# A graph layer on one core: receivers loaded first, a ring of eight for the counting, a handover by buffers, and scores in the drain

### What is the reference?

```python
# x: 50000 x 256; 12500 edges (src, dst sorted), each with 64 features and a weight
xn = layernorm(x)
cut = 0.5 * (cos(edge_weight * pi / 5) + 1) * (edge_weight < 5)
msgs = embed_table[node_type][src] * ((edge_attr @ W_dist + b_dist) * cut[:, None])
agg = segment_sum(msgs, dst, 50000)
gnn = concat([xn, agg], 1) @ W_comb + b_comb
q, k, v = split(rmsnorm(xn) * g_pre @ w_qkv)       # 4 heads of 32
context = softmax(k over all nodes) @ v            # with 4 memory columns
mix = rmsnorm(context @ softmax(q)  @ w_out + b_out) * g_out + xn-residual
x1 = x + gnn + mix
score = layernorm(x1) @ wr + br
sel = the 24999 rows of highest score
x2 = x1; x2[sel] += ffn(layernorm(x1)[sel]) * score[sel]
```

### Which lines change?

The receivers (`dst`) are loaded ahead of everything else, with a semaphore of their own; VectorE converts them and builds the one-hot pairs in a ring of eight in place of four, and the work on edge weights, the other casts and one clearing move behind the counting. The bias row for the table follows the edges, ScalarE's cosine follows the weights' preparation, and the clearing of the edge features follows the constants. Between the sweeps the semaphore `stage_a_done` goes: loads wait for the last normalised block, keys and sums; gathers wait for the last scatter; TensorE waits for the matrix. Constants of the selection are computed ahead of the last step of the first sweep. Scores and their parameters of 92 blocks are computed in two of the last steps of the second sweep, the rest behind it.

```diff
-        hot_p = la(4, P, dt=BF16)
-        hot_c = la(4, COLS, dt=BF16)
+        hot_p = la(8, P, dt=BF16)
+        hot_c = la(8, COLS, dt=BF16)
...
-            sp.dma_start(fill, a["L0_gnn_b_comb"].rearrange("(o n) -> o n", o=1).to_broadcast([P, C])).then_inc(fill_in, 16)
-            sp.wait_ge(pool_init, 4)
...
-            for k, name in enumerate(("dst", "src")):
+            for k, (name, landed) in enumerate((("dst", dst_in), ("src", edges_in))):
+                sp.wait_ge(pool_init, 1 + 2 * k)
...
+            sp.dma_start(fill, a["L0_gnn_b_comb"].rearrange("(o n) -> o n", o=1).to_broadcast([P, C])).then_inc(fill_in, 16)
             load(st_qkv, a["L0_mix_w_qkv"].rearrange("(k p) n -> p k n", p=P))
...
-            sp.wait_ge(stage_a_done, 1)
+            sp.wait_ge(normed, NB)
+            sp.wait_ge(keys_ready, NB)
+            sp.wait_ge(sums_ready, NB)
             for k in range(4):
                 sp.wait_ge(xs_stored[k], 16 * len(range(k, NB, 4)))
...
             pool.wait_ge(added, 16 * NT)
-            pool.wait_ge(stage_a_done, 1)
...
             sc.preload_act_table(ACT.Sin)
-            act.wait_ge(angle_ready, 1)
-            sc.activation(cut2, cut2, ACT.Sin).then_inc(cos_ready, 1)
             act.wait_ge(fill_in, 16)
             act.dma_start(agg_tab.rearrange("(p r) c -> p r c", p=P), fill.unsqueeze(1).to_broadcast([P, TABLE // P, C])).then_inc(table_filled, 16)
-
-            sc.preload_act_table_set("natural_log_exp_and_others")
             act.wait_ge(weights_in, 16 * N_WEIGHTS)
...
+            act.wait_ge(angle_ready, 1)
+            sc.activation(cut2, cut2, ACT.Sin).then_inc(cos_ready, 1)
+            sc.preload_act_table_set("natural_log_exp_and_others")
             act.wait_ge(slots_ready, 1)
...
+            SCORED = (NB - 6) * J
+
+            def scores(lo, hi, rows=P):
+
+                chain(v.scalar_tensor_tensor(t_cmp[0:rows, lo:hi], stat2[0:rows, lo:hi, 0], wr_sum[0:rows, 0:1], dot2[0:rows, lo:hi], ALU.mult, ALU.subtract))
+                chain(v.tensor_tensor(t_cmp[0:rows, lo:hi], t_cmp[0:rows, lo:hi], stat2[0:rows, lo:hi, 1], ALU.mult))
+                chain(v.tensor_scalar(w_all[0:rows, lo:hi], t_cmp[0:rows, lo:hi], -1.0, br_c[0:rows, 0:1], ALU.mult, ALU.add))
+
+            def parameters(lo, hi):
+
+                r = stat2[:, lo:hi, 1]
+                chain(v.tensor_scalar(t_cmp3[:, 0, lo:hi], r, 1.0, None, ALU.add))
+                chain(v.reciprocal(t_cmp3[:, 1, lo:hi], t_cmp3[:, 0, lo:hi]))
+                v.tensor_copy(stat2[:, lo:hi, 2], w_all[:, lo:hi])
+                return v.tensor_tensor(r, r, t_cmp3[:, 1, lo:hi], ALU.mult)
...
-            dve.wait_ge(edges_in, 96)
+            dve.wait_ge(dst_in, 32)
...
+            PEEL_E = 8 + NT % 8
+            for t in range(PEEL_E):
+                hot(t, t % 8, t - 7)
+            with dve.Fori(0, (NT - PEEL_E) // 8) as i:
+                for k in range(8):
+                    hot(i * 8 + (PEEL_E + k), (PEEL_E + k) % 8, i * 8 + (PEEL_E + k - 7))
+            v.memset(stat2[:], 0.0)
+            dve.wait_ge(edges_in, 64)
...
             def step_a(s):
+                if s.i is None and s.base == NB + 2:
+                    selection_constants()
...
-            v.tensor_tensor(g_g[:], g_f[:], gout_r[:], ALU.mult)
-            selection_constants()
+            v.tensor_tensor(g_g[:], g_f[:], gout_r[:], ALU.mult).then_inc(g_ready, 1)
...
-            v.tensor_copy(small[:, 5:6], small[:, 4:5]).then_inc(stage_a_done, 1)
...
+                if s.i is None and s.base == NB + 2:
+                    scores(0, SCORED)
+                if s.i is None and s.base == NB + 3:
+                    parameters(0, SCORED)
...
-            chain(v.scalar_tensor_tensor(t_cmp, mean, wr_sum[:, 0:1], dot2[:], ALU.mult, ALU.subtract))
-            chain(v.tensor_tensor(t_cmp, t_cmp, r, ALU.mult))
-            v.tensor_scalar(w_all[:, 0:COLS - J], t_cmp[:, 0:COLS - J], -1.0, br_c[:, 0:1], ALU.mult, ALU.add)
...
+            scores(SCORED, COLS - J)
+            scores(COLS - J, COLS, TAIL)
...
-            pe.wait_ge(stage_a_done, 1)
+            pe.wait_ge(contrib_ready, NT)
+            pe.wait_ge(g_ready, 2)
```

More of the change, by code:

```diff
@@ L303, in graph_layer @@
         rel_v = lt(COLS)
-        t_rr = lt(COLS)
         hot_d = lt(COLS, 2, REL, dt=F16)
@@ L340, in graph_layer @@
         edges_in = sem("edges_in")
+        dst_in = sem("dst_in")
         table_filled = sem("table_filled")
@@ L396, in graph_layer @@
         added = sem("added")
-        stage_a_done = sem("stage_a_done")
         g_step = sem("g_step")
@@ L499, in load @@
                 sp.dma_start(dst, src, allow_slow_non_contiguous=spread).then_inc(weights_in, 16)
-            sp.dma_start(fill, a["L0_gnn_b_comb"].rearrange("(o n) -> o n", o=1).to_broadcast([P, C])).then_inc(fill_in, 16)
-            sp.wait_ge(pool_init, 4)
             n_full = FULL_LANES * NT
-            for k, name in enumerate(("dst", "src")):
-                sp.dma_start(ends[0:FULL_LANES, k], a[name][0:n_full].rearrange("(p t) -> p t", t=NT)).then_inc(edges_in, 16)
-                sp.dma_start(ends[FULL_LANES:FULL_LANES + 1, k, 0:LAST_LANE], a[name][n_full:E].rearrange("(p t) -> p t", p=1)).then_inc(edges_in, 16)
+            for k, (name, landed) in enumerate((("dst", dst_in), ("src", edges_in))):
+                sp.wait_ge(pool_init, 1 + 2 * k)
+                sp.dma_start(ends[0:FULL_LANES, k], a[name][0:n_full].rearrange("(p t) -> p t", t=NT)).then_inc(landed, 16)
+                sp.dma_start(ends[FULL_LANES:FULL_LANES + 1, k, 0:LAST_LANE], a[name][n_full:E].rearrange("(p t) -> p t", p=1)).then_inc(landed, 16)
             sp.dma_start(cut[0:FULL_LANES, :], a["edge_weight"][0:n_full].rearrange("(p t) -> p t", t=NT)).then_inc(edges_in, 16)
             sp.dma_start(cut[FULL_LANES:FULL_LANES + 1, 0:LAST_LANE], a["edge_weight"][n_full:E].rearrange("(p t) -> p t", p=1)).then_inc(edges_in, 16)
+            sp.dma_start(fill, a["L0_gnn_b_comb"].rearrange("(o n) -> o n", o=1).to_broadcast([P, C])).then_inc(fill_in, 16)
             load(st_qkv, a["L0_mix_w_qkv"].rearrange("(k p) n -> p k n", p=P))
@@ L526, in _ @@
             part112 = FULL_LANES // 16 * 16
+            sp.wait_ge(pool_init, 4)
             load(attr[0:part112], a["edge_attr_64"][0:part112 * NT, :].rearrange("(p t) c -> p t c", t=NT))
@@ L585, in _ @@
             g.iota(ends[:, 1], pattern=[[0, NT]], base=0, channel_multiplier=0).then_inc(pool_init, 1)
-            g.memset(attr, 0.0).then_inc(pool_init, 1)
             g.iota(iota_c[:], pattern=[[1, iota_c.shape[1]]], base=0, channel_multiplier=0, allow_small_or_imprecise_dtypes=True)
@@ L602, in _ @@
                             compare_op=ALU.is_ge, fill=0.0, base=DH - 1, pattern=[[DH, HEADS], [0, DH]], channel_multiplier=-1).then_inc(constants_ready, 1)
+            g.memset(attr, 0.0).then_inc(pool_init, 1)
             pool.wait_ge(weights_in, 16 * N_WEIGHTS)
@@ L955, in _, with hot @@
             v.memset(acc, 0.0)
-            v.memset(xr, 1.0)
+            v.memset(xr[:, :, :, C:C + 4], 1.0)
             v.memset(rms[:], 0.0)
-            v.memset(stat2[:], 0.0)
             chain(v.memset(dot2[:], 0.0))
             dve.wait_ge(constants_ready, 3)
-            dve.wait_ge(edges_in, 96)
+            dve.wait_ge(dst_in, 32)
+            v.tensor_scalar(ei[:, 0], ends[:, 0], 2, 127, ALU.logical_shift_right, ALU.bitwise_and)
+            v.tensor_scalar(ei[:, 1], ends[:, 0], 9, 2, ALU.logical_shift_right, ALU.logical_shift_left)
+            chain(v.tensor_scalar(ei[:, 2], ends[:, 0], 3, None, ALU.bitwise_and))
+            chain(v.tensor_tensor(ei[:, 1], ei[:, 1], ei[:, 2], ALU.bitwise_or))
+            v.tensor_copy(dst_p, ei[:, 0])
+            chain(v.tensor_copy(dst_c, ei[:, 1]))
+            def hot(t, k, used):
+                wait(dve, hot_used, used)
+                v.tensor_scalar(hot_p[:, k], iota_h[:, 0:P], dst_p[:, bass.ds(t, 1)], None, ALU.is_equal)
+                v.tensor_scalar(hot_c[:, k], iota_h[:, 0:COLS], dst_c[:, bass.ds(t, 1)], None, ALU.is_equal).then_inc(hot_ready, 1)
+            PEEL_E = 8 + NT % 8
[6 more added lines that the diff above has]
+            dve.wait_ge(edges_in, 64)
             chain(v.tensor_scalar(cut2, cut, -1.0, None, ALU.mult))
@@ L966, in _ @@
             v.tensor_scalar(cut2, cut2, float(np.pi) / 2, None, ALU.add).then_inc(angle_ready, 1)
[L967 to L970, removed]
             v.tensor_copy(dst_f, ends[:, 0])
-            v.tensor_copy(dst_p, ei[:, 0])
-            chain(v.tensor_copy(dst_c, ei[:, 1]))
             v.tensor_copy(ident_b[:], ident[:])
-            chain(v.tensor_scalar(ei[:, 0], ends[:, 0], 0xFF00, None, ALU.bitwise_and))
+            v.tensor_scalar(ei[:, 0], ends[:, 0], 0xFF00, None, ALU.bitwise_and)
             chain(v.tensor_scalar(ei[:, 1], ends[:, 0], 0xFF, None, ALU.bitwise_and))
@@ L978, in _ @@
             chain(v.tensor_copy(dst_hl[:, 1], ei[:, 1]))
-            def hot(t, k, used):
```

(21 more changed lines are left out.)

### What did one profiled run look like?

The page is one execution under the profiler, slowest core; times in us unless marked ns, Lnnn a source line. Parts: engine busy times, 40 slices in busy tenths (PEclk is TensorE's granted clock), DMA queues, the critical chain, the costliest instruction groups (busy, mean ns, idle before and its releaser), DMA issues.

```text
span 2849.1 us, 72047 instructions
## 1 busy us (share of the span) xinstructions
PE 2567.0 (90%) x18109; PEld 1934.0 (68%) x18109; DVE 2221.4 (78%) x7573; ACT 1543.7 (54%) x4197; POOL 1817.4 (64%) x1496
## 2 busy tenths in 40 slices
PE   6499999999969999999999912799999999999997
PEld 1277777777758888888888712466666666666665
DVE  7488888888859999999999977567667676676673
ACT  0277777777728888888888830233233232332331
POOL 1266666666658888888888611465665666656653
PEclk9899999999989999999999955899999999999999
DMA  8866666666569999999999802222322323223221
GB/s 263 89 191 193 187 194 191 186 192 195 170 157 235 255 255 251 255 253 253 256 252 255 224 27 22 62 75 71 78 76 70 79 75 75 75 72 80 74 72 47
DMA packets 322338, 433.11 MB, mean 152 GB/s; under 512 B 165517, under 2 KB 243662, under 8 KB 322142
## 3 DMA queue, kind: packets, MB, share of 16 engines
q1 hardware_dynamic: 190270, 290.12, 34.0%
q0 software_dynamic: 106624, 128.86, 23.1%
q10 hardware_dynamic: 25376, 13.31, 2.6%
HBM read 251.42 MB, written 155.23 MB: 143 GB/s over the span
## 4 chain that ended last, share of the span: by engine, by line
PE 56%; DVE 17%; issue 10%; DMA 6%; ACT 6%; DVEq 2%; POOL 2%; SPq 0%; ACTq 0%; POOLq 0%
PE bank L1457 51%; DVE area L1212 3%; ACT area L850 3%; PE bank L1515 3%; DVE area L1191 2%; DMA area<-area 2%; DMA area<-agg_tab,idx_b 2%; DVE area L1201 2%; PE bank L1499 2%; POOL area L660 1%; DMA layer_out<-area 1%; DMA slot_tab<-area 1%; DVE area L1272 1%; DVE area L1301 1%; ACT area L754 1%
## 5 line engine op out<-in xcount | busy, mean ns | idle before, releaser
L660 POOL DMA_INDIRECT area<-agg_tab,idx_b x392 | 616.7, 1573 | 120.5 <-issue 105.2
L875 ACT ACTIVATE area<-bank,b_c 128x512 f32<-128x512 f32 x392 | 269.4, 687 | 718.8 <-PE bank L1457 718.8
L1457 PE MATMUL bank<-area,w_s 128*128 128x512 bf16 x2352 | 519.3, 381 | 37.2 <-DMA area<-area 35.5
L1457 PE MATMUL bank<-w_s,area 128*128 128x256 bf16 x4704 | 521.4, 273 | 0.0
L1457 PEld LDWEIGHTS bank<-w_s,area 128*128 128x128 bf16 x4704 | 459.4, 98 | 64.4
L691 POOL DMA_INDIRECT area<-layer_out,area x196 | 206.6, 1054 | 396.3 <-issue 226.7
L1457 PEld LDWEIGHTS bank<-area,w_s 128*128 128x128 bf16 x2352 | 227.1, 98 | 317.9 <-issue 42.6
L1457 PE MATMUL bank<-area 128*128 128x257 f32 (+5 forms) x1693 | 293.9, 346 | 59.9 <-DVE area L984 28.0
L1457 PEld LDWEIGHTS bank<-area 128*128 128x128 f32 (+4 forms) x1693 | 218.5, 168 | 119.1 <-DVE area L984 41.2
L1457 PE MATMUL bank<-wc_s,area 128*128 128x256 bf16 (+1 forms) x2352 | 275.7, 274 | 13.8 <-DVE area L1191 13.7
L1405 DVE TENSOR_TENSOR area<-area 128x512 bf16<-128x512 f32 x392 | 271.5, 693 | 13.5
(11 more groups left out here) (301 smaller groups left out, 4976.9 us busy)
## 6 DMA issues: line engine op xcount, KB each, us to landing
area<-in_x SPq DMA_DIRECT2D x194, 512.0 KB, 4.8
xs_tab<-area SPq DMA_DIRECT2D x98, 512.0 KB, 3.2
area<-xs_tab SPq DMA_DIRECT2D x98, 512.0 KB, 7.7
layer_out<-area SPq DMA_DIRECT2D x97, 512.0 KB
agg_tab<-area ACTq DMA_DIRECT2D x1, 12800.0 KB, 59.2
area<-agg_tab,idx_b POOLq DMA_INDIRECT x392, 6.9
area<-layer_out,area POOLq DMA_INDIRECT x196
area<-row_tab,area POOLq DMA_INDIRECT x196
```

What stands on the lines that cost most here:

```text
L660: g.indirect_dma_start(x_r[:, k, j], None, agg_tab, bass.IndirectOffsetOnAxis(ap=idx_b[:, k, j:j + 1], axis=0), bounds_check=TABLE - 1, co ...
L875: sc.activation(h_f[:, m % 4], psum[2 + m % 4][:], ACT.Gelu_apprx_tanh, bias=b1_c[:, m:m + 1]).then_inc(h_act, 1)
L1457: return t_.matmul(o, lhs, rhs, start=first, stop=last)
```

### How fast was the old version?

| what | before |
| --- | --- |
| time, median of three | 2852.22 us |
| profiled execution: time, span | 2851.14 us, 2849.1 us |
| TensorE busy, VectorE, ScalarE, GpSimd | 90%, 78%, 54%, 64% |
| first key matmul of the first sweep on the chain | 123.38 us |
| fill of the table issued on ScalarE's queue | 17.55 us |
| slot store issued on the same queue | 78.90 us |
| GpSimd gathers of the second sweep (L660, 392): busy, idle ahead of them, of that issue | 616.7, 120.5, 105.2 us |

### What was expected?

Stages run in sequence, so time taken out at their handovers moves everything behind, unless another wait closes the gap. Start 8, handover 9.5 and drain 2 sum to 19.5 us, so 2832 us, in 2824 to 2841.

### What happened to the run time?

The edit saved 0.85% of the run time.

The changed kernel took 2827.81 us (median of four runs, 2826.46 to 2833.30) against 2852.15 us before: a ratio of 0.9915, 95% interval 0.9902 to 0.9927, or 24.3 us less.

What follows compares the result with a forecast made beforehand.

Steps and rivals of the forecast that it cites:

- the start: Start of the kernel: slot store begins when the table fill ends near 71 us; 8 us won, 15 if not behind it.
- the handover: Handover to the second sweep: loads at about 796.5 us, gathers near 801 or 803; 8 to 10.8 us kept, likeliest 9.5.
- the drain: Drain behind the second sweep: scores' three wide steps took 2.2 us, short ones stay; with the smaller parameter step, 2 us.
- The first part: Start: the slot store, issued at 78.90 us before, could be issued about 15 us earlier.
- The second part: Start: the slot store stands behind the table fill in the same ScalarE queue and starts at its end near 71 us.
- The third part: Start: from the table fill's end near 71 us, the slot store needs its 35.40 us.
- the 7 that the prediction set aside: Start: slot store standing behind the table fill leaves 8 us won, in place of 15 if it need not.
- The ring of eight: Counting at the start: halves the loop turns, which cost roughly 0.5 us each; another 5 us earlier.
- TensorE starts only 2 or 3 us earlier: Handover: TensorE's start in the second sweep gains only 2 or 3 us, but the gathers were later than it.
- the scores' three wide steps: Drain: the scores that began at 1660.68 us took 2.2 us in three wide steps; short ones stay.
- the parameters, which the prediction held for a remainder: Drain: the smaller parameter step, counted together with the scores' 2.2 us steps as 2 us.

### Why was the prediction right in its total and wrong in three of its steps?

The forecast was 2832 us, from 8 us at the start, 9.5 at the handover and 2 in the drain; 2827.81 us were measured, inside its range of 2824 to 2841 and 4.2 us below its point, since the start and the drain were both put too low. The main cause of the 24 us is that two waits end earlier: the slot gathers that open the first sweep begin 13.4 us earlier (101.66 in place of 115.10 us), and the table gathers that open the second sweep follow the last sums 9.0 us sooner (6.15 in place of 15.14 us). With the start alone put back, the slot gather came 11.7 to 13.2 us later than in kernels run beside it; with the handover alone put back, the total rose by 9.0 us against the changed kernel's ratio. Both sweeps kept their length to within 4 us in every profiled execution (679.07 to 681.77 and 813.91 to 817.56 us), so what is won ahead of them is passed on.

**The start: the term was too small (8 us forecast, 13.4 measured; 11.7 to 13.2 in runs side by side).** The prediction took the store to be ready 15 us earlier, to begin when the fill of the table ends near 71 us, and to need its 35.40 us from there. The first part nearly held: the store was issued 13.8 us earlier. The second part held as a mechanism: the store waits for the fill. The windows of the changed kernel (span, busy times by engine, granted clock, DMA share, GB/s) show the fill's stream gone soon after 70 us:

```profile
66.00:70.00 4.00, 0.00 (x0) 0.00 (x0) 3.79 (x16) 0.00 (x0) 0.89 (x1) 0.50 1.07 372
70.00:74.00 4.00, 0.00 (x0) 0.00 (x0) 3.40 (x18) 1.96 (x6) 0.33 (x1) 0.50 1.16 72
74.00:78.00 4.00, 3.18 (x13) 2.57 (x13) 2.00 (x13) 1.66 (x6) 0.00 (x0) 0.50 1.93 6
78.00:82.00 4.00, 2.77 (x7) 0.95 (x7) 1.32 (x3) 2.40 (x7) 0.00 (x0) 0.50 1.92 5
```

From 74 us on, all that moves is a few GB/s at a DMA share of nearly two: the store's small pieces. With the fill held back by 29 us, the store landed 12.2 us later though it was issued at the same time.

The third part failed: the store did not need 35.40 us from the fill's end. The fill landed at 74.9 and not near 71, and the whole 35.40 us behind that would have left a gain of 4 us; but the store landed at 100.86, 26 us behind the fill. The counts of DMA packets show why. The fill moves in packets of 1 KB and the store in 12,544 pieces of 16 bytes, together nearly all of the 25,376 packets of ScalarE's queue. From 65.1 to 68 us not one packet under 512 B moved; from the store's issue to the fill's landing (65.11 to 74.87 us) it was 4,248, a third of the store. With the fill held back, it was at most 875 by its landing (64.80 to 81.13 us). In that order:

```profile
DMA packets 1097, 1.12 MB, mean 387 GB/s; under 512 B 0, under 2 KB 1097, under 8 KB 1097
```

```profile
DMA packets 6258, 2.13 MB, mean 218 GB/s; under 512 B 4248, under 2 KB 6258, under 8 KB 6258
```

```profile
DMA packets 6205, 5.47 MB, mean 335 GB/s; under 512 B 875, under 2 KB 6205, under 8 KB 6205
```

So the store's pieces begin as the fill's stream runs dry, from 68 us on, and not when its last part lands. On the chip where several kernels ran side by side the store took 31.53 us with no fill in its way and 32.56 to 34.59 us when issued nine to ten microseconds ahead of the fill's landing; in the first pair it was 35.40 and 35.75. So the fill's tail cost at most 3 us and not the 7 that the prediction set aside. The Trainium skill's "DMA: Bandwidth & Descriptors", section "Queues, rings and completion order", says that a copy issued by ScalarE is split over up to 16 rings, one on each DMA engine, that each engine takes the descriptors of a ring in their order, and that completion is not in order for one issuing engine. The trace agrees with the order: none of the store's pieces moved while the fill was in full stream, from 65.1 to 68 us. How the two copies were split over the engines no run here shows.

Three smaller things were inside the 13.8 us by which the store was issued earlier. The ring of eight did what was said: a turn of eight tiles took 3.84 us where two turns of four took 4.31 (2.15 each). One more edit belongs here: VectorE clears 128x64 elements at its start (0.11 us) where it cleared 128x4160 (3.52 us), so that it is free when the receivers land. And about 3.4 us of the earlier start were lost to a collision that the prediction didn't see. The timeline of the changed kernel (start us, us, engine, line, operation):

```profile
4.09 5.32 POOL L604 MEMSET area<- 128x6272 f32 x1
...
5.91 3.57 DVE L976 TENSOR_SCALAR area<-area 128x98 int32<-128x98 int32 x1 [3.10 <-DMA area<-in_dst]
...
9.45 0.19 DVE L978 TENSOR_SCALAR area<-area 128x98 int32<-128x98 int32 x1
```

The same conversion took 0.20 us before. It was stretched to 3.57 us, to the end of GpSimd's clearing of the edge features at 9.41, which the change moved to just this place. The Trainium skill's "SBUF — State Buffer", section "Who interferes with whom", says that GpSimd and VectorE share one pair of ports, that tensor_scalar in a two-port mode wants it, and that whoever comes second is blocked for the other's whole instruction. The trace agrees with the blocking: the conversion ends 0.07 us after the clearing.

**The handover: right in size (9.5 us forecast, 9.0 measured), wrong about TensorE.** The prediction let the gathers begin 4.8 us behind the last sums, at 801 where the kernel before has those at 796.19; they began 6.15 us behind them, as the first load took 5.28 us. It also said that TensorE starts only 2 or 3 us earlier. That step failed: TensorE started 7.9 us earlier behind the last sums. It had waited 9.37 us for its own rows, a load from `xs_tab`, and the loads moved ahead for it too. Its first matmuls of the second sweep, in the kernel before, the changed kernel and the kernel in which only the loads wait for the matrix (start us, us, engine, line, operation, and the wait ahead of it):

```profile
811.85 2.72 PE L1457 MATMUL bank<-wq_s,area 128*128 128x128 bf16 x24 [9.37 <-DMA area<-xs_tab]
```

```profile
791.22 2.72 PE L1470 MATMUL bank<-wq_s,area 128*128 128x128 bf16 x24 [1.14 <-DVE g_g L1182]
```

```profile
793.24 2.72 PE L1471 MATMUL bank<-wq_s,area 128*128 128x128 bf16 x24 [6.29 <-DMA area<-xs_tab]
```

Behind the last sums that is 15.66, 7.79 and 12.94 us, where the first gather comes 15.14, 6.15 and 12.35 us behind them. Both starts move together, so no run separates them. The trace says more about the opening. VectorE's first sum of the second sweep needs the gathered block and TensorE's products; in the changed kernel the products end at 797.66 us (793.73 + 3.93), the sum begins at 800.73 with the gathers' landing as its last wait (0.28 us; 2.29 before), and TensorE then stands idle 3.45 us for that sum:

```profile
800.73 1.66 DVE L1206 SCALAR_TENSOR_TENSOR area<-bank,rms,area 128x256 f32<-128x256 f32 x4 [0.28 <-DMA area<-agg_tab,idx_b]
802.45 4.46 PE L1470 MATMUL bank<-wc_s,area 128*128 128x256 bf16 x24 [3.45 <-DVE area L1206]
```

So the sweep opens with the gathers, as predicted. That they pace all of it is not shown. In the changed kernel's sweep of 817.56 us GpSimd is busy 703.1 us with 105.2 of issue ahead of its gathers, but TensorE is busy 792.8. Between 850 and 1000 us the gathers' line makes 50.8% of the chain of waits there, and 3.3% in the kernel before.

**The drain: 2 us forecast, 3 to 4 measured, from another place.** The prediction counted the scores' three wide steps, 2.2 us, as the gain of moving the scores into the drain. Their short ends still take 1.5 us on the path (1642.41 to 1643.89), 1.05 less than the steps they replace, and that was given back to the microsecond: the parameters stand ahead of the last refinements on VectorE and run into GpSimd's subtraction of the feed-forward weights. Before, two of the refinement steps ran into it, with 3.53 and 3.73 us where they take 0.17 elsewhere. In the timeline of the changed kernel, GpSimd's two rows and VectorE's four:

```profile
1629.99 3.81 POOL L678 TENSOR_TENSOR w_s<-area,w_s 128x2048 bf16<-128x2048 f32 x1 [26.52 <-ACT w_s L854]
1633.75 3.96 POOL L679 TENSOR_TENSOR w_s<-area,w_s 128x2048 bf16<-128x2048 f32 x1
```

```profile
1627.68 0.48 DVE L913 TENSOR_SCALAR area<-stat 128x368 f32<-128x368 f32 x1
1628.19 2.45 DVE L914 RECIPROCAL area<-area 128x368 f32<-128x368 f32 x1
1630.68 3.47 DVE L915 COPY stat<-area 128x368 f32<-128x368 f32 x1
1633.99 4.39 DVE L916 TENSOR_TENSOR stat<-stat,area 128x368 f32<-128x368 f32 x1
```

The copy and the product took 0.52 and 0.85 us where they stood before, on 392 columns in place of 368. From the start of the subtraction to the refinement step that VectorE does once it is over, it took 7.6 us before (1649.14 to 1656.77) and 8.6 now (1629.99 to 1638.62). In all runs but one the drain is therefore 34.65 to 34.68 us long, with the scores in it or behind it. The gain is the parameters' own: among the one-hot rows of the selection they had been on the path with 3 to 4 us, as their steps on VectorE take 4.3 us in a row there (1738.47 to 1742.75 in the kernel before; selection 98.47 to 99.01 us with them moved, 102.09 and 102.49 without). So the step that failed is the source: the scores gave nothing, and the parameters, which the prediction held for a remainder, gave the 3 to 4 us.

**The sum.** 13.4 + 9.0 + 3.6 = 26.0 us for the marks of the profiled pair, less 0.7 and 0.4 in the sweeps: 24.9. The profiled execution itself gained only 17.8 us, since its drain and third sweep took 2.1 and 5.0 us longer; the four runs gained 24.3 in the median. What those 7 us are is told at the end. They are not laid to the change: the other three executions took 4.8 to 6.8 us less than the profiled one, and the kernel that differs from this one only in that its loads wait for the matrix has 34.68 and 1085.19 us in the same two stretches. Open is why the total rose by only about 8 us with the start put back, where the slot gather moved by 12 to 13: the intervals of the totals are wide enough to hold both, the first two sweeps were each 0.8 to 3.2 us shorter than in the kernels beside it, and the third sweep's length differs by up to 5 us from one execution to the next.

### What carries over to other kernels?

When a stage opens with a transfer, look at what holds that transfer in its own queue, and price it by the work left once the queue runs dry, not by its whole time behind the earlier one's landing. Where two sweeps meet, ask which engine is the last to get going in the second one, and let its inputs wait for the buffers they need and nothing else; here that was worth 9 us. Look for every engine that those inputs hold: here TensorE's start moved with the gathers'. Work moved into a wait is free only if no other engine holds what it needs there: twice in this change VectorE's operations were stretched, by 3.4 and by 6.5 us, about to the end of a long GpSimd instruction.

### What did the runs show of the hardware that was not expected?

An issue takes longer while an earlier copy is on its way in the same queue. The instruction that issues the slot store took 0.41 us in the kernel before, with the fill landed, 2.62 us in the changed kernel, with the fill's tail ahead of it, and 11.31 us with the fill held back and in full stream. From the view of the store's tile, in that order (engine, operation, duration in ns, start us):

```profile
L732 ACTq DMA_DIRECT2D slot_tab<-area x1: 406/406/406, 78.9 to 78.9; - x1
```

```profile
L730 ACTq DMA_DIRECT2D slot_tab<-area x1: 2623/2623/2623, 65.1 to 65.1; - x1
```

```profile
L731 ACTq DMA_DIRECT2D slot_tab<-area x1: 11306/11306/11306, 64.8 to 64.8; - x1
```

The store is slow for its size: 196 KB, written in runs of four 4-byte slots, take 31.53 us with no fill in the way, where up to 387 GB/s moved while the fill was on its way. That its small pieces make it so is likely but not shown, as no run wrote it in longer ones. It is still the longest single wait at the start; the change left it as it was.

TensorE's clock at the third sweep's opening rises sooner in some executions than in others. In the 38 us that begin 22 us after the list is finished, the windows of the kernel before, the changed kernel, the one with the start put back and the one with the handover put back (span, busy times with counts for TensorE, its loads, VectorE, ScalarE and GpSimd, granted clock, DMA share, GB/s):

```profile
1787.21:1825.21 38.00, 28.52 (x135) 13.85 (x134) 24.36 (x52) 12.86 (x18) 11.15 (x11) 0.81 0.14 32
```

```profile
1764.36:1802.36 38.00, 27.48 (x114) 12.12 (x113) 22.10 (x48) 12.86 (x18) 10.00 (x9) 0.76 0.14 32
```

```profile
1767.77:1805.77 38.00, 27.65 (x126) 13.03 (x125) 23.40 (x50) 12.86 (x18) 10.47 (x10) 0.83 0.14 32
```

```profile
1768.79:1806.79 38.00, 27.63 (x107) 11.60 (x106) 21.39 (x45) 12.21 (x18) 9.99 (x9) 0.75 0.14 32
```

Where the granted clock averages 0.80 to 0.83, TensorE gets 126 to 135 matmuls done there and the third sweep takes 1083.9 to 1085.2 us; where it averages 0.75 or 0.76, there are 106 to 114 and the sweep takes 1087.7 to 1088.9 us. The engine had been nearly idle for 22 us before, at 0.50 to 0.58, the lower level of 1.2 GHz for most of it. The kernel before is in the first group and the changed kernel's profiled execution in the second, but kernels that differ only in their start or handover fall on both sides, so this is not laid to the change; what decides it wasn't found. The 2.1 us in the drain of the changed kernel's profiled execution are of the same kind: eight matmuls of the last block took 3.14 us there and 1.97 before, at a granted clock of 0.72 against 1.00 in those six microseconds.
